# Two gated attention and feed-forward layers on one core: the experts' products over token rows sorted by expert, in plain fp32, with resident weights

## The diff under test

Only `experts` changes, with two DRAM buffers in `build`. The 16 tiles of 112 tokens go through the shared network first, as 16 blocks. Meanwhile VectorE works out the router's choice, and from it a position for each of a token's two rows in a list sorted by expert, in which every expert's part is rounded up to a multiple of 128 rows. GpSimd scatters the normalised rows, each with its weight and its final row number, into that list in DRAM (`sorted_x`), which had been filled with blank rows. The list is then read back as 35 blocks of 128 rows. PE transposes each block, multiplies it by the weights of the one expert that owns it (a weight offset is loaded into a PE register), and the weighted results are scattered to `sorted_y`. At the end both rows of each token are read back and added to x. All products are plain fp32, with tokens as the stationary and weights as the moving operand, and all nine networks' weights are loaded once, into `wall`.

```diff
+WE = KC * 2 * I + IC * D
+XW = D + 2
+NB = 2 * T // P + E - 1
+XB, YB = 6, 3
...
+        wall = c.sb("e_wall", [P, (E + 1) * WE])
+        xnT = K["attT"]
+        xb = c.sb("e_xb", [P, XB, XW])
...
+        N = NT + NB
+        tokens = lambda i: TT if i < NT else P
+        ROUTE = 4
...
         @block.sync
+            weights(E, ...shared_gate_up..., ...shared_down..., shared_in)
+            sp.wait_ge(iota_done, 6)
+            for b in range(NB):
+                sp.dma_start(sorted_x[b * P:(b + 1) * P, 0:D + 1], blank[:, :]).then_inc(blank_in, 16)
+                sp.dma_start(sorted_x[:, D + 1:D + 2].rearrange("(b p) c -> p b c", p=P),
+                             blank_row[:, :].bitcast(F32).unsqueeze(2)).then_inc(blank_in, 16)
+            for e in range(E):
+                weights(e, ...w_gate_up[e]..., ...w_down[e]..., wall_in)
+            for r in range(2):
+                sp.wait_ge(scattered[r], 16 * NT)
+            for b in range(NB):
+                if b >= XB:
+                    sp.wait_ge(y_out[(b - XB) % YB], 16 * ((b - XB) // YB + 1))
+                sp.dma_start(xb[:, b % XB, :], sorted_x[b * P:(b + 1) * P, :]).then_inc(xb_in[b % XB], 16)
+            for s in range(YB):
+                sp.wait_ge(y_out[s], 16 * len(range(s, NB, YB)))
+            for g in range(NT // 4):
+                for r in range(2):
+                    rows_of = sorted_y[r * T:(r + 1) * T, :].rearrange("(p t) d -> p t d", t=NT)
+                    sp.dma_start(gathered[:, r, 4 * g:4 * g + 4, :], rows_of[:, 4 * g:4 * g + 4, :]).then_inc(y_in[g], 16)
...
         @block.gpsimd
+            for r in range(2):
+                if r == 0:
+                    pool.wait_ge(placed, 1)
+                    pool.wait_ge(blank_in, 16 * (NB + 1))
+                else:
+                    pool.wait_ge(scattered[0], 16 * NT)
...
+                for t in range(NT):
+                    pool.indirect_dma_start(sorted_x[:, :], bass.IndirectOffsetOnAxis(ap=posi[:, r, t:t + 1], axis=0),
+                                            xn[:, t, :], None).then_inc(scattered[r], 16)
+            for b in range(NB):
+                pool.wait_ge(y_done, NT + b + 1)
+                pool.indirect_dma_start(sorted_y[:, :], bass.IndirectOffsetOnAxis(ap=xb[:, b % XB, D + 1:D + 2].bitcast(I32), axis=0),
+                                        y[:, b % YB, :], None).then_inc(y_out[b % YB], 16)
...
         @block.vector
+            for i in range(N + 2):
+                if NT <= i + 1 < N:
+                    x_turned(i + 1)
+                if i < N:
+                    product(i)
+                if i >= 2:
+                    result(i - 2)
+                if i == 0:
+                    softmax()
+                if i == 1:
+                    probabilities()
+                    choose(0)
+                if i == 2:
+                    choose(1)
+                if i == 3:
+                    count()
+                if i == 4:
+                    weigh()
+                if i == 5:
+                    begin()
+                    position()
+                if i == 6:
+                    owners()
+            dve.wait_ge(y_done, N)
+            for r in range(2):
+                for g in range(NT // 4):
+                    dve.wait_ge(y_in[g], 32)
+                    of = K["x"][:, 4 * g:4 * g + 4, :].rearrange("p t d -> p (t d)")
+                    dve.tensor_tensor(of, of, gathered[:, r, 4 * g:4 * g + 4, :].rearrange("p t d -> p (t d)"), ALU.add).then_inc(added, 1)
...
         @block.tensor
+            def up(i, at):
+                if i >= 2:
+                    pe.wait_ge(h_done, i - 1)
+                if i >= NT:
+                    pe.wait_ge(xT_done, i - NT + 1)
+                x_of = lambda k: xnT[:, k, i * TT:(i + 1) * TT] if i < NT else xT[:, i % 2, k, :]
+                for bank, col, done in ((g_bank, 0, g_full), (u_bank, I, u_full)):
+                    for k in range(KC):
+                        mm = pe.matmul(bank[i % 2][0:tokens(i), 0:I], x_of(k), wall[:, bass.ds(at + k * 2 * I + col, I)],
+                                       start=(k == 0), stop=(k == KC - 1))
+                    mm.then_inc(done, 1)
...
+            def down(i, at):
+                pe.wait_ge(hT_done, i + 1)
+                if i:
+                    pe.wait_ge(y_done, i)
+                for j in range(IC):
+                    mm = pe.matmul(y_bank[0:tokens(i), 0:D], hT[:, i % 2, j, 0:tokens(i)],
+                                   wall[:, bass.ds(at + KC * 2 * I + j * D, D)], start=(j == 0), stop=(j == IC - 1))
+                mm.then_inc(d_full, 1)
+            def weights_of(i):
+                if i < NT:
+                    return NR
+                return pe.value_load(offset[0:1, i - NT:i - NT + 1], min_val=0, max_val=(E - 1) * WE)
+            for i in range(N + 2):
+                if NT <= i + 1 < N:
+                    x_turn(i + 1)
+                if i == NT:
+                    pe.wait_ge(wall_in, 2 * E * 16)
+                    pe.wait_ge(offsets_set, 1)
+                if i < N:
+                    at[i] = weights_of(i)
+                    up(i, at[i])
+                if i == 0:
+                    route()
+                if i == ROUTE:
+                    prefix()
+                if 1 <= i <= N:
+                    turn(i - 1)
+                if i >= 2:
+                    down(i - 2, at[i - 2])
```

More of the change, by code:

```diff
@@ L667, in experts @@
         c = Core(nc, ctx)
[L668 to L683, removed]
+        NR = E * WE
@@ new lines, in experts @@
+        pr, key, rest, ranks, chosen, scan, swap, place, *pick = (routing(i) for i in range(10))
+        irank, mx, tot = c.sb("e_irank", [TT, E], I32), c.sb("e_mx", [TT, NT]), c.sb("e_tot", [TT, NT])
+        rows, rounded = c.sb("e_rows", [TT, E]), c.sb("e_rounded", [TT, E], I32)
+        padded, base, base_b, slot = (c.sb(f"e_{m}", [TT, E]) for m in ("padded", "base", "base_b", "slot"))
+        weight, pos, posi = c.sb("e_weight", [TT, 2, NT]), c.sb("e_pos", [TT, 2, NT]), c.sb("e_posi", [TT, 2, NT], I32)
@@ L684, in experts @@
+        dest = c.sb("e_dest", [TT, 2, NT], I32)
+        firsti, first, owns, owner = (c.sb("e_firsti", [1, NB], I32), c.sb("e_first", [1, NB]), c.sb("e_owns", [1, NB, E]),
+                                      c.sb("e_owner", [1, NB]))
+        offset = c.sb("e_offset", [1, NB], I32)
+        stepi, below, ones = c.sb("e_stepi", [TT, TT], I32), c.sb("e_below", [TT, TT]), c.sb("e_ones", [TT, TT])
         g_bank = [c.ps(f"e_g{i}", [P, 512]) for i in range(2)]
@@ L691, in experts @@
[L691 to L695, removed]
@@ new lines, in experts @@
+        iota_done, rank_done = c.sem("e_iota"), c.sem("e_rank")
+        o_full, o_read, t_full, t_read = c.sem("e_o_full"), c.sem("e_o_read"), c.sem("e_t_full"), c.sem("e_t_read")
+        r_full, exp_go, exp_done, small = c.sem("e_r_full"), c.sem("e_exp_go"), c.sem("e_exp"), c.sem("e_small")
+        counted, prefix_full, placed, offsets_set = c.sem("e_counted"), c.sem("e_prefix"), c.sem("e_placed"), c.sem("e_offsets")
+        marked, scattered = c.sem("e_marked"), [c.sem(f"e_scattered{r}") for r in range(2)]
@@ new lines, in experts @@
+        xb_in, y_out = [c.sem(f"e_xb_in{s}") for s in range(XB)], [c.sem(f"e_y_out{s}") for s in range(YB)]
+        x_full, xT_done = c.sem("e_x_full"), c.sem("e_xT")
+        g_full, u_full, sil_done, h_done = c.sem("e_g_full"), c.sem("e_u_full"), c.sem("e_sil"), c.sem("e_h")
+        tr_full, hT_done, d_full, y_done = c.sem("e_tr_full"), c.sem("e_hT"), c.sem("e_d_full"), c.sem("e_y")
+        y_in, added = [c.sem(f"e_y_in{g}") for g in range(NT // 4)], c.sem("e_added")
+        block = ctx.enter_context(nc.Block())
@@ L711, in _ @@
             with nc.allow_non_contiguous_dma(reason="router weights, 8 to a row"):
[L712 to L718, removed]
+                sp.dma_start(wr[:, :, :], a["L0_ffn_gate_w"].rearrange("(k p) e -> p k e", p=P)).then_inc(wr_in, 16)
@@ new lines, in _ @@
+            weights(E, a["L0_ffn_shared_gate_up"].rearrange("(k p) n -> p k n", p=P),
+                    a["L0_ffn_shared_down"].rearrange("(k p) n -> p k n", p=P), shared_in)
+            sp.wait_ge(iota_done, 6)
+            for b in range(NB):
+                sp.dma_start(sorted_x[b * P:(b + 1) * P, 0:D + 1], blank[:, :]).then_inc(blank_in, 16)
+            with nc.allow_non_contiguous_dma(reason="a row of its own for every padding row"):
+                sp.dma_start(sorted_x[:, D + 1:D + 2].rearrange("(b p) c -> p b c", p=P),
+                             blank_row[:, :].bitcast(F32).unsqueeze(2)).then_inc(blank_in, 16)
@@ L730, in _ @@
[L730 to L754, removed]
+            for r in range(2):
[4 more added lines that the diff above has]
+                    pool.wait_ge(scattered[0], 16 * NT)
+                pool.tensor_copy(xn[:, :, D], weight[:, r, :]).then_inc(marked, 1)
```

(138 more changed lines are left out.)

198 lines of the change are left out of this document (69 added, 129 removed).

## The computation

```python
def _L0_ffn_ref(hidden_states, gate_w, w_gate_up, w_down, shared_gate_up, shared_down):
    E, K, H, I = 8, 2, 256, 512
    x = hidden_states.reshape(-1, orig_shape[-1])
    shared_out = _silu_and_mul(x @ shared_gate_up) @ shared_down
    probs = jax.nn.softmax(x @ gate_w, axis=-1)
    topk_w, topk_i = lax.top_k(probs, K)
    topk_w = topk_w / jnp.sum(topk_w, axis=-1, keepdims=True)
    combine = jnp.sum(jax.nn.one_hot(topk_i, E, dtype=x.dtype) * topk_w[..., None], axis=1)
    def body(acc, we):
        wg, wd, cw = we
        h = _silu_and_mul(x @ wg) @ wd
        return (acc + cw[:, None] * h, None)
    moe_out, _ = lax.scan(body, jnp.zeros_like(x), (w_gate_up, w_down, combine.T))
    return (moe_out + shared_out).reshape(orig_shape)
...
    x = x + jnp.tanh(g_xattn[0]) * _L0_xattn_ref(_layernorm(x), ctx_2048, ...)
    x = x + jnp.tanh(g_ffn[0]) * _L0_ffn_ref(_layernorm(x), ...)
    x = x + jnp.tanh(g_xattn[1]) * _L1_xattn_ref(_layernorm(x), ctx_2048, ...)
    x = x + jnp.tanh(g_ffn[1]) * _L1_ffn_ref(_layernorm(x), ...)
```

## Baseline

| | before |
|---|---|
| time, median of 3 runs | 3326.16 us |
| the profiled execution's own time | 3329.43 us |
| its span | 3327.0 us |
| mean granted TensorE clock | 0.971 of full speed |
| PE / weight loads busy | 3123.0 us (94%) / 2822.4 us (85%) |
| VectorE / ScalarE / GpSimd busy | 2218.2 / 1807.6 / 1818.6 us (67% / 54% / 55%) |
| DMA | 203.85 MB, 61 GB/s on the mean |

### Profiler output for the unedited kernel

How to read it: one execution, slowest core, us unless ns; L and a number is a source line. 1 busy time by engine, 2 the same in 40 slices (tenths; PEclk the granted TensorE clock), 3 DMA queues, 4 the chain that set the end, 5 groups by cost and what they waited for, 6 DMA issues and landing times. The chain is left out here.

```text
span 3327.0 us, 65298 instructions
## 1 busy us (share of the span) xinstructions
PE 3123.0 (94%) x23304; PEld 2822.4 (85%) x23304; DVE 2218.2 (67%) x3434; ACT 1807.6 (54%) x3277; POOL 1818.6 (55%) x1890
## 2 busy tenths in 40 slices
PE   5999999986999999579999999999999999995999
PEld 4999999986999999558888888888888888884998
DVE  5888888874222222547877787777778777875554
ACT  3666666652223232146666666666666666662443
POOL 3888888872434433155556556565655565541332
PEclk9999999996999999789999999999999999996999
DMA  5544444421100100020111111111101111104000
GB/s 140 151 147 145 147 146 145 146 71 38 39 20 19 38 19 0 0 69 30 54 54 45 35 54 54 35 46 54 52 28 54 54 45 35 54 13 152 7 6 11
DMA packets 88460, 203.85 MB, mean 61 GB/s; under 512 B 25408, under 2 KB 64688, under 8 KB 83376
## 3 DMA queue, kind: packets, MB, share of 16 engines
q1 hardware_dynamic: 86288, 202.93, 19.5%
q10 hardware_dynamic: 2112, 0.12, 0.1%
HBM read 184.94 MB, written 14.42 MB: 60 GB/s over the span
## 5 line engine op out<-in xcount | busy, mean ns | idle before, releaser
L1454 DVE TENSOR_TENSOR a_probT<-a_p,a_probT 125x448 fp32r<-125x448 f32 x768 | 459.4, 617 | 155.5 <-ACT a_probT L1387 152.4
L1387 ACT CAST a_probT<-a_p 125x448 fp32r<-125x448 f32 x768 | 396.2, 538 | 255.3 <-PE a_p L1571 251.5
L1448 DVE TENSOR_REDUCE a_mxs<-a_s 112x1 f32<-112x1500 f32 x256 | 439.8, 1718 | 96.2 <-PE a_s L1559 92.7
L1586 PE MATMUL a_o<-a_probT,a_val 125*64 125x224 f32 x3072 | 473.1, 277 | 1.7 <-DVE a_probT L1454 0.9
L1571 PE MATMUL a_p<-ident,a_prob 112*125 112x112 f32 x3072 | 438.6, 274 | 2.5 <-DVE a_probT L1454 2.3
L1571 PEld LDWEIGHTS a_p<-ident,a_prob 112*125 112x125 f32 x3072 | 387.7, 188 | 43.7 <-issue 26.7
L1380 ACT ACTIVATE a_prob<-a_s,a_mxs 112x1500 f32<-112x1500 f32 x256 | 389.8, 1523 | 15.6 <-DVE a_mxs L1448 14.5
L1586 PEld LDWEIGHTS a_o<-a_probT,a_val 125*64 125x64 f32 x3072 | 337.8, 136 | 38.0 <-issue 24.5
L742 POOL TENSOR_TENSOR e_hT_lo<-e_h,e_hT_hi 128x448 fp32r<-128x448 f32 x144 | 167.7, 1164 | 353.4 <-ACT e_hT_hi L789 353.4
L438 POOL TENSOR_TENSOR l_rows_lo<-l_raw,l_rows_hi 125x512 fp32r<-125x512 f32 x192 | 273.2, 1423 | 105.1 <-ACT l_rows_hi L473 105.1
L1304 POOL TENSOR_TENSOR a_two<-a_picked 64x224 f32<-64x224 f32 x128 | 84.2, 658 | 433.5 <-DVE a_picked L1466 433.5
(11 more groups left out here) (279 smaller groups left out, 9297.7 us busy)
## 6 DMA issues: line engine op xcount, KB each, us to landing
l_rawT<-in_ctxT SPq DMA_DIRECT2D x32, 1500.0 KB, 6.2
a_rawT<-in_ctxT SPq DMA_DIRECT2D x32, 1500.0 KB, 6.2
l_raw<-in_ctx SPq DMA_DIRECT2D x32, 1344.0 KB
e_gu_in<-in_L_ffn_w_gate_up SPq DMA_DIRECT2D x8, 1024.0 KB, 5.0
W_hi<-w_out_hi SPq DMA_DIRECT2D x32, 192.0 KB, 2.4
W_lo<-w_out_lo SPq DMA_DIRECT2D x32, 192.0 KB, 2.4
l_raw<-in_ctx SPq DMA_DIRECT2D x32, 156.0 KB
e_down_in<-in_L_ffn_w_down SPq DMA_DIRECT2D x8, 512.0 KB, 5.8
```

What stands on the lines that cost most here:

```text
L1387: act.copy(p_target(j, f, 0), p_source(i)).then_inc(p_hi[i], 1)
L1448: dve.tensor_reduce(mxs[:, j:j + 1], s_bank[0:TT, :, 0:GW], AX.XY, ALU.max, negate=True).then_inc(max_done, 1)
L1454: dve.tensor_tensor(p_target(j, f, 1), p_source(i), p_target(j, f, 0).bitcast(F32), ALU.subtract).then_inc(p_read[i], 1)
L1586: mm = pe.matmul(o_bank[0:2 * PW, at:at + 2 * TT], flat(val[:, ch, j, :, :]), flat(probT[j % 2][:, ch, :, :]), start=(ch == 0), stop=(ch = ...
```

## A guess before measuring

The prediction took PE to bound the experts' stage: 310 + 10 + 20 + 20 + 30 = 390 us against 575, so 185 us saved and 3141 us. It predicted 3140 us, between 3100 and 3200.

## On the chip

The edit saved 7.8% of the run time.

| | before | after |
|---|---|---|
| time, median | 3327.22 us (4 runs, 3323.58 to 3329.7) | 3067.89 us (4 runs, 3065.16 to 3069.57) |
| ratio after / before | | 0.9221, 95% interval 0.9205 to 0.9237 |
| span of the profiled execution | 3327.0 us | 3063.4 us |
| PE busy | 3123.0 us (94%) | 2850.4 us (93%) |
| VectorE / ScalarE / GpSimd busy | 2218.2 / 1807.6 / 1818.6 us | 2140.2 / 1698.2 / 1649.9 us |

The account below looks back on a forecast made before the run.

Parts of the forecast that it names:

- The rival: In the sorted blocks, each scatter holds GpSimd 12 us: 35 blocks take 420 instead of 206 us, time about 3355; slower: 0.04.
- seven ninths: In the experts' stage, the share of token rows removed: 9 x 1792 become 16 x 112 shared and 35 x 128 sorted.
- 50 us of reserves: Allowances added to PE's work in the loop: 20 us stall, 20 us register loads, 10 us start at low clock.
- 51 blocks and the router: PE's work in the loop: 51 blocks at 5.9 us make 301 us, with the router some 310.
- wait for the sort: Sorting must fit under the 16 shared blocks, about 95 us; a stall of 20 us was allowed.
- 35 loads of a weight offset: In the sorted blocks, loading 35 offsets into PE's registers may show 0.6 us each, 20 us.
- low clock at the start: At the start of the stage, 10 us added for PE running at low clock.
- tail, beyond the old gap of 27.2 us: New work at the stage's end: last scatter, gather of 3.7 MB at 150 GB/s, adds, about 30 us.
- the old stage's 575 us: From the router's first product (793.25) to PE's last product before the gap (about 1367.9), all on the path.
- 150 GB/s for the weights: Rate for blanks and weights, 19 MB, taking about 125 us, from some 45 us before the loop.

## Afterwards

### Why the direction was right and the size too small

**The main cause.** The stage is bound by PE before and after (busy 529 of 531 us in the old loop, 305 of 307 in the new), and the change leaves out most of PE's rows: 9 x 1792 = 16128 become 16 x 112 + 35 x 128 = 6272. The profiled span fell from 3327.0 to 3063.4 us. Router and experts' products took 575 us before (793.25 to 1367.9) and 307 us after. Without the router (17.8 us before, 8.6 after) it is 557 and about 299. The plain fp32 products work against this: put alone into the dense kernel they made it 130 us slower, its products 686 us long. So leaving out rows, in blocks of the new shape, is worth about 387 us of the products (686 to 299), and the plain products take 129 back (686 against 557).

**What the forecast had right.** It took PE as the limit and priced a block from plain products seen elsewhere in the trace: 5.9 us. Measured were 5.82 us for a sorted and 5.55 us for a shared block. With half of the up products left out a block fell to 4.10 us while every other engine kept its work, so nothing else held a block above that. The rival, GpSimd held for 12 us by a scatter, did not come about: a scatter took 0.94 to 1.2 us. One reading was wrong, but the sum does not use it: the rows removed were put at seven ninths, and 16128 to 6272 is 61%, since every token still needs three of the nine networks and the sorted list is padded.

**The step that failed.** The sum added 50 us of reserves to PE's work, for three costs that no row showed: 20 us of waiting for the sort, 20 us for 35 register loads, 10 us of low clock. All were put into the likeliest case at once. By the profiled spans (264 us apart; the medians are 259 apart), the terms measured:

| term of the sum | forecast, us | measured, us |
|---|---|---|
| 51 blocks and the router | 310 | 301 (35 x 5.82 + 16 x 5.55 + 8.6) |
| wait for the sort | 20 | 0.9 |
| 35 loads of a weight offset | 20 | 0 |
| low clock at the start | 10 | 3 |
| waits at the loop's end and the rest | 0 | 2 |
| tail, beyond the old gap of 27.2 us | 30 | 22.3 |
| earlier start of the loop | 0 | -13.4 |
| stages behind | 0 | -4.7 |
| **sum, against the old stage's 575 us** | **390** | **311** |

- *The register loads:* the forecast allowed 0.6 us for each, a figure that no run shows. With constant offsets the kernel took 3066.4 us, as with the loads (3067.9), and in both a block is 5.82 us long. On PE's timeline the product behind a load starts before the transposes ahead of it have drained. So the loads seem to lie beside products already queued; how long one takes by itself no run shows.
- *The sort:* PE waited 0.9 us for it, at 871 us. The forecast slowed it twice. It took 150 GB/s for the weights, which was what an earlier stage had asked for and no limit: here they came at 369 to 407 GB/s (782 to 810 us) and were in long before the sort ended. And it added 20 us to bounds that had already been rounded up. What set the end was the positions, 46 us into the loop, and the 32 scatters behind them, 41 us. That the wait was only 0.9 us is close to chance: 16 scatters more cost 23 us, 19.8 of them in PE's wait and 1.6 in the slower block behind it. PE's order also left less cover than the forecast's 16 shared blocks, since the first sorted block's transposes stand ahead of the last shared block; moving them behind it was not tried.
- *The start:* both sums began at the same point of the stage. But the change also takes work out from ahead of it. GpSimd splits no weights while VectorE normalises x, and VectorE forms no low parts of the transposed x. The first product comes 33.2 instead of 46.6 us after the stage's first instruction on PE. Holding back the splits alone, in the kernel before, gave 6.4 us of these 13.4: two of VectorE's 16 normalising instructions had stood for 4.9 and 2.4 us beside them. That the rest is the low parts (PE's waits between its transposes and the first product fell from 5.9 to 0.6 us) and small change was read from the trace and not tried.
- *The tail:* the gap ahead of the next stage grew by 22.3 us, and not by 30. Its 3.7 MB came in about 16 us, sooner than at 150 GB/s.
- *The stages behind* ended 4.7 us sooner though nothing in them changed. Runs of the kernel before differ by 6 us among themselves, so nothing is made of this.

The terms that missed by most were those without a row, and they all missed to the same side. The range was built around that sum and went down by 40 us only, less than the 50 us of reserves: with all three at nothing the sum gives 3091 us, already below the range's end of 3100.

### What to carry to other kernels

When one engine is busy all through a stage, price its own work from rows, and put each side task on the path only where it outlasts what hides it; costs without a row belong in the range, not in the sum. A rate read from a stage that did not need more is a demand and not a limit. When work hides exactly under other work (here the sort under the shared blocks), neither half of a rearrangement gains alone: an earlier sort gained nothing, three shared blocks moved behind the sorted ones gained nothing, and both together gained about 6 to 9 us. And when a mean hides unlike instructions, ask for the shortest, the median and the longest before explaining it.

### What the runs showed of the hardware that was not expected

- Two of VectorE's 16 normalising instructions (112 x 256, fp32) took 4.90 and 2.42 us and ended with the GpSimd splits beside them (4.63 us for two, 2.39 for one); the other 14 took about 0.41 us. With those splits held back, and nothing else changed, all 16 took 0.40 to 0.41 us. The Trainium skill says, in "GPSIMD Engine Reference", section Specifications, that GpSimd shares its SBUF interfaces with VectorE, with contention for VectorE instructions in a 2-port performance mode or with two SBUF inputs. This pair of runs shows such contention, not as a slower rate but as an instruction held for the whole of the other's; whether the normalising instruction is of the kinds named, no run shows.
- DMA moved 369 to 407 GB/s in slices of about 2 us while the weights came in. The Trainium skill's "HBM Reference", section Specifications (TRN2), gives about 425 GB/s for a core streaming alone; the trace comes close.
- One DMA of 17.5 KB, written as 4480 separate values of 4 bytes, took 11.9 us from issue to landing, as long as a weight load of 512 KB (12.5 us). Part of that is its place behind 35 stores of 128.5 KB that took 6.9 us to land; but from 773 to 779.58 us the DMA engines were 95% busy and moved only 41 GB/s.
- The granted clock was 1.00 in the products ahead of the router's 64 records of 8 columns each, 0.72 on the mean during them and 0.50 (1.2 GHz) behind them, though PE was busy all through; the next block's up products took 6.3 us instead of 3.4. Run ahead of the first block, the same records took 11.2 us at a clock of 0.55, and 8.6 us behind it.
